# A square root in eight VectorE passes in place of ten: a 12-bit code, then the rest times a corrected reciprocal root

## What was changed

Before, the root of `b` (two float32 rows at a time) is put together from a float16 head `sh16`, a short step `x1` of 16 bits, and a last rest; ten passes per row, and ScalarE squares `sh16` and, after four more passes, `x1`. After, the head is an integer code `root_code` in 16 bits; the rest `b - code^2` is multiplied by `y0 * (1.5 - (b + code^2) * y0^2)`, a Newton step on the reciprocal root, and added to the code; eight passes per row. ScalarE squares the code and, right behind it and without a wait for VectorE, `y0`. ScalarE's slot 6 now stands behind both squares, where it stood between the two before. The number of steps in VectorE's counted chain stays 40 to a pair.

```diff
-        sh16 = (others[:, :, :, :].rearrange("p f c w -> p (f c w)").bitcast(F16)[:, 0:2 * CH * W]
-                .rearrange("p (f c w) -> p f c w", f=2, c=CH))
+        root_code = (others[:, :, :, :].rearrange("p f c w -> p (f c w)").bitcast(I16)[:, 0:2 * CH * W]
+                     .rearrange("p (f c w) -> p f c w", f=2, c=CH))
...
                     y0, b = tmp[f][3:5]
                     dve.wait_ge(halfrecip, n2 + f + 1)
                     dve.wait_ge(rows_done, n2 + f + 1)
-                    stt(sh16[:, f], b, 2.0, y0, ALU.mult, ALU.mult).then_inc(root16, 1)
+                    stt(root_code[:, f], b, 2.0, y0, ALU.mult, ALU.mult).then_inc(root16, 1)
                 slot(6)
                 for f in F:
-                    rsq, b = tmp[f][0], tmp[f][4]
+                    rest, b = tmp[f][0], tmp[f][4]
                     dve.wait_ge(root16sq, n2 + f + 1)
-                    u(tt(rsq, b, rsq, ALU.subtract))
-                for f in F:
-                    rsq, b, mx, y0, x1 = tmp[f][0:5]
+                    u(tt(rest, b, rest, ALU.subtract))
+                for f in F:
+                    rest, b = tmp[f][0], tmp[f][4]
+                    u(stt(b, b, 2.0, rest, ALU.mult, ALU.subtract))
+                slot(7)
+                for f in F:
+                    b, ysq = tmp[f][4], tmp[f][6]
+                    dve.wait_ge(halfrecipsq, n2 + f + 1)
+                    u(stt(b, b, -1.0, ysq, ALU.mult, ALU.mult))
+                for f in F:
+                    y0, b = tmp[f][3:5]
+                    u(stt(y0, b, 1.5, y0, ALU.add, ALU.mult))
+                for f in F:
+                    rest, b, mx, y0 = tmp[f][0:4]
+                    u(tt(rest, rest, y0, ALU.mult))
+                for f in F:
+                    rest = tmp[f][0]
+                    u(tt(rest, root_code[:, f], rest, ALU.add))
+                slot(8)
+                for f in F:
+                    root, b, mx = tmp[f][0:3]
+                    u(stt(h9[:, bass.ds(2 * i + f, 1), :], root[:, 0:1, :], 1.0 / GRID, mx[:, 0:1, :], ALU.mult, ALU.mult))
+                for f in F:
+                    root, b, mx = tmp[f][0:3]
                     u.row(f)
-                    stt(short(x1), rsq, STEP, y0, ALU.mult, ALU.mult).then_inc(rstep, 1)
-                for f in F:
-                    x1, t = tmp[f][4], tmp[f][6]
-                    dve.wait_ge(rstep, n2 + f + 1)
-                    u(stt(t, short(x1), 2.0 / STEP, sh16[:, f], ALU.mult, ALU.mult))
-                for f in F:
-                    rsq, t = tmp[f][0], tmp[f][6]
-                    u.row(f)
-                    tt(rsq, rsq, t, ALU.subtract).then_inc(root_rest, 1)
-                slot(7)
-                for f in F:
-                    rsq, xsq = tmp[f][0], tmp[f][6]
-                    dve.wait_ge(rstepsq, n2 + f + 1)
-                    u(tt(rsq, rsq, xsq, ALU.subtract))
-                for f in F:
-                    x1, s1 = tmp[f][4], tmp[f][6]
-                    u(stt(s1, short(x1), 1.0 / STEP, sh16[:, f], ALU.mult, ALU.add))
-                for f in F:
-                    rsq, b, mx, y0 = tmp[f][0:4]
-                    u(tt(rsq, rsq, y0, ALU.mult))
-                for f in F:
-                    rsq, s1 = tmp[f][0], tmp[f][6]
-                    u(tt(rsq, s1, rsq, ALU.add))
-                slot(8)
-                for f in F:
-                    rsq, b, mx = tmp[f][0:3]
-                    u(stt(h9[:, bass.ds(2 * i + f, 1), :], rsq[:, 0:1, :], 1.0 / GRID, mx[:, 0:1, :], ALU.mult, ALU.mult))
-                for f in F:
-                    rsq, b, mx = tmp[f][0:3]
-                    u.row(f)
-                    stt(others[:, f], rsq[:, 1:CH, :], 1.0 / GRID, mx[:, 1:CH, :], ALU.mult, ALU.mult).then_inc(hypots, 1)
+                    stt(others[:, f], root[:, 1:CH, :], 1.0 / GRID, mx[:, 1:CH, :], ALU.mult, ALU.mult).then_inc(hypots, 1)
                 dve.wait_ge(hypots, n2 + 2)
...
                     s.activation(y0, b, ACT.Abs_reciprocal_sqrt, scale=4.0).then_inc(halfrecip, 1)
                 slot(5)
                 for f in F:
-                    rsq = tmp[f][0]
+                    rest = tmp[f][0]
                     act.wait_ge(root16, n2 + f + 1)
-                    s.activation(rsq, sh16[:, f], ACT.Square).then_inc(root16sq, 1)
+                    s.activation(rest, root_code[:, f], ACT.Square).then_inc(root16sq, 1)
+                for f in F:
+                    y0, ysq = tmp[f][3], tmp[f][6]
+                    s.activation(ysq, y0, ACT.Square).then_inc(halfrecipsq, 1)
                 slot(6)
-                for f in F:
-                    x1, xsq = tmp[f][4], tmp[f][6]
-                    act.wait_ge(root_rest, n2 + f + 1)
-                    s.activation(xsq, short(x1), ACT.Square, scale=1.0 / STEP).then_inc(rstepsq, 1)
                 slot(7)
                 slot(8)
                 slot(9)
```

More of the change, by code:

```diff
@@ L65 @@
 GRID = 2.0 ** 11
-STEP = 2.0 ** 12
 ROUND = 1.5 * 2.0 ** 23
@@ L377, in tower_kernel @@
         gx_sums = [sem("gx_sums_0"), sem("gx_sums_1")]
-        backs_out = sem("backs_out"); fronts_out = sem("fronts_out"); root_rest = sem("root_rest")
+        backs_out = sem("backs_out"); fronts_out = sem("fronts_out")
         maxima = sem("maxima"); recips = sem("recips")
@@ L383, in tower_kernel @@
         root16 = sem("root16"); root16sq = sem("root16sq")
-        rstep = sem("rstep"); rstepsq = sem("rstepsq")
+        halfrecipsq = sem("halfrecipsq")
         root_in = sem("root_in"); root_seed = sem("root_seed")
```

## The program it belongs to

```python
x = x                                   # (16, 3, 256, 256)
Ix = dwconv(x, kx); Iy = dwconv(x, ky)  # 3x3 Sobel, per channel
G = hypot(Ix, Iy)
h = sum(G, axis=1)                      # 16 images of 256 rows x 256
h = concat([cls_tok, h], axis=1)        # 257 tokens of 256
h = h + attn(layernorm(h))              # 27 tokens of largest norm are the queries, 16 heads
h = h + ffn(layernorm(h))               # quantized 256->1024, conv of 3 taps, silu, quantized 1024->256
```

## Baseline

| What | Value |
|---|---|
| time, median of 3 runs | 1442.15 us (1441.89 to 1443.86) |
| span of the profiled execution | 1445.4 us |
| VectorE (DVE) busy | 1279.4 us (89%) |
| TensorE (PE) busy | 805.6 us (56%) |
| ScalarE (ACT) busy | 739.5 us (51%) |
| GpSimd (POOL) busy | 202.6 us (14%) |
| chain that ended last | VectorE 44%, TensorE 14%, DMA 10%, ScalarE 10%, issue 6% |

### Profiler output for the unedited kernel

How to read it: one execution, slowest core, us unless ns; L and a number is a source line. 1 busy time by engine, 2 the same in 40 slices (tenths; PEclk the granted TensorE clock), 3 DMA queues, 4 the chain that set the end, 5 groups by cost and what they waited for, 6 DMA issues and landing times.

```text
span 1445.4 us, 11062 instructions
## 1 busy us (share of the span) xinstructions
PE 805.6 (56%) x3316; PEld 636.9 (44%) x3316; DVE 1279.4 (89%) x1962; ACT 739.5 (51%) x1319; POOL 202.6 (14%) x244
## 2 busy tenths in 40 slices
PE   3573400257648764357648773356648774389664
PEld 1341200146437553245536563245536563267553
DVE  7999999899999989989999989989999998812586
ACT  2212324257486764257476765247476864233682
POOL 0011002003213113003223113003222110000000
PEclk8876755677779886577768885567768886587676
DMA  8001504319446518118455617208364410100001
GB/s 215 1 15 15 114 11 78 53 22 164 73 77 103 109 27 142 36 20 152 74 91 91 121 15 140 50 8 132 49 104 79 67 15 30 30 0 1 0 1 29
DMA packets 56367, 92.31 MB, mean 64 GB/s; under 512 B 8643, under 2 KB 37491, under 8 KB 55795
## 3 DMA queue, kind: packets, MB, share of 16 engines
q0 software_dynamic: 41664, 64.50, 27.3%
q1 hardware_dynamic: 14066, 26.31, 7.7%
q10 hardware_dynamic: 576, 0.79, 0.3%
HBM read 22.84 MB, written 4.25 MB: 19 GB/s over the span
## 4 chain that ended last, share of the span: by engine, by line
DVE 44%; PE 14%; DMA 10%; ACT 10%; issue 6%; POOL 0%; DVEq 0%; ACTq 0%
DVE arena L614 16%; DVE arena L617 14%; DMA arena<-nrows_mem 4%; DMA arena<-img 3%; PE psum L1809 2%; DVE arena L984 2%; ACT arena L1447 2%; PE psum L1824 2%; PE psum L1936 2%; DMA arena<-h 2%; DMA arena<-zT 2%; ACT arena L1307 2%; DVE red L630 1%; DVE arena L611 1%; DVE arena L1098 1%
## 5 line engine op out<-in xcount | busy, mean ns | idle before, releaser
L614 DVE TENSOR_TENSOR arena<-arena 128x768 f32<-128x768 f32 (+2 forms) x496 | 455.4, 968 | 13.0 <-ACT arena L1366 11.6
L617 DVE SCALAR_TENSOR_TENSOR arena<-arena 128x768 f32<-128x768 f32 (+2 forms) x224 | 201.5, 949 | 0.1
L1824 PE MATMUL psum<-zT,w1q 128*128 128x257 f32 x512 | 141.9, 417 | 11.0 <-ACT zT L1619 7.3
L1824 PEld LDWEIGHTS psum<-zT,w1q 128*128 128x128 f32 x512 | 107.6, 211 | 31.6 <-issue 8.8
L1809 PE MATMUL psum<-gpad,win 128*128 128x257 f32 x288 | 86.7, 445 | 35.3 <-ACT gpad L1461 35.2
L590 POOL DMA_DIRECT2D h<-others x60 | 51.5, 859 | 384.0 <-DVE others L617 304.8
L1399 ACT ACTIVATE arena<-arena 128x768 f32<-128x768 int16 x32 | 27.0, 844 | 136.3 <-DVE arena L617 135.9
L1809 PEld LDWEIGHTS psum<-gpad,win 128*128 128x128 f32 x288 | 63.6, 225 | 51.2 <-ACT gpad L1461 38.9
L984 DVE TENSOR_REDUCE arena<-arena 128x288 f32<-128x2304 f32 (+1 forms) x17 | 65.2, 3867 | 11.3 <-ACT arena L1448 11.1
L1307 ACT ACTIVATE arena<-arena 128x256 f32<-128x256 f32 x65 | 23.5, 410 | 95.3 <-DVE arena L617 67.0
L1809 PE MATMUL psum<-gpad,onehotT 128*128 128x257 f32 x216 | 56.5, 405 | 23.5 <-ACT gpad L1461 23.5
(11 more groups left out here) (259 smaller groups left out, 2118.0 us busy)
## 6 DMA issues: line engine op xcount, KB each, us to landing
arena<-img POOLq DMA_DIRECT2D x42, 384.0 KB, 7.6
arena<-nrows_mem POOLq DMA_DIRECT2D x42, 384.0 KB, 8.3
img<-x SPq DMA_DIRECT2D x84, 129.0 KB, 4.0
arena<-arena POOLq DMA_DIRECT2D x21, 384.0 KB, 8.4
h<-others POOLq DMA_DIRECT2D x60, 128.0 KB, 2.7
arena<-zT POOLq DMA_DIRECT2D x12, 384.0 KB, 8.6
out<-out SPq DMA_DIRECT2D x16, 256.0 KB
img<-x SPq DMA_DIRECT2D x48, 64.5 KB, 4.4
```

The source lines that it names most:

```text
L614: return v.tensor_tensor(o, a, b, op)
L617: return v.scalar_tensor_tensor(out=o, in0=a, scalar=s, in1=b, op0=op0, op1=op1)
L1824: ins = mm(bank[:, 0:S], w1q[:, k, t * P:(t + 1) * P], zT[:, k, b, :], start=(k == 0), stop=(k == DT - 1))
```

## Timing with the edit

Run time went down by 2.8%.

The changed kernel takes 1403.17 us (median of 4 runs, 1399.62 to 1404.55) against 1443.01 us before (4 runs): a ratio of 0.972, 95% interval 0.9706 to 0.9734, or 39.8 us less. VectorE lost 55.5 us of busy time (1279.4 to 1223.9), so some 16 us of it did not reach the end.

What follows compares the result with a forecast made beforehand. VectorE was taken as busy almost all the time but not alone in setting the pace. Of 55.7 us removed, 13.9 (group 0) plus 14 (4.7 per group in three) gave 28 us off: 1414 us, range 1401 to 1429.

Steps and rivals of the forecast that it cites:

- the term for the silu: Behind pair 3, groups 1 to 3: ScalarE, no longer held by a square, finishes the silu sooner; 3.0 us per group.
- Group 0 comes off in full: Group 0's four pairs run on VectorE without a wait, so all 4 x 3.5 = 13.9 us come off.
- The passes saved ahead of a handover that the gradient DMAs end buy nothing: Groups 1 to 3, pairs 1 to 2 and 2 to 3: gradient DMA lands last, so nothing is counted.
- The half: Pair 0 to 1, groups 1 to 3: ScalarE was held by attention's transposes, which move up; half granted, 1.7 us.
- the hold: ScalarE's square at L1415, held 3.0 us before the change, ahead of the silu behind pair 3.
- Nothing from the maxima to the next group's start: From the last maximum behind the silu to the next group's pair 0: forecast gain 0.
- Denser passes crowd the DMAs into each other, over 3 us at each handover: Nine handovers between pairs each stretch over 3 us, ending near 1446 us; chance of slower by over 0.2%: 0.02.
- The end of the program: The last group's attention and feed-forward, claimed to gain nothing.

## Afterwards

### Why the prediction was right on the way and short on the size

The kernel became 39.8 us faster (1443.0 to 1403.2 us). The main cause is the two VectorE passes taken from each of 32 rows, 55.5 us of VectorE's busy time, of which a part was lost in waits for the gradients' DMAs. With the eight passes alone and ScalarE's old order the kernel took 1406.9 us, 37.2 us less than the kernel before on the same chip (1444.1); with ten passes and ScalarE's new order alone it took 1429.9 us, 14.2 us less. The two overlap, because either one brings the silu, and with it VectorE's last maxima of a group, sooner.

The forecast was 28 us less, 1414 us. The measured time lies 2.2 us inside the lower end of its range, and the traces put the missing 11 us in two places: 9.1 us in the term for the silu and 2.4 us in a stretch forecast to gain nothing.

- **Group 0 comes off in full: right.** The forecast was 13.9 us, because VectorE's root passes wait for nothing there; the start of group 1 moved by 13.7 us.
- **The passes saved ahead of a handover that the gradient DMAs end buy nothing: right.** In groups 1 to 3 the next pair of rows starts only when its gradients have landed. The forecast gave pairs 1 to 2 and 2 to 3 nothing and pair 0 to 1 half of 3.5 us, 5.1 us in all; the traces show 5.2 us. Pair 0 to 1 gained 2.1, 2.7 and 1.4 us, until the absolute values there waited for the DMA too, and the other six handovers lost 0.1 to 0.2 us each. The half was a guess that came out near, not a price that was worked out. VectorE's wait for the absolute values grew from 18.6 to 41.5 us. With the two passes put back in pairs 1 and 2 alone, 21 us of work, the kernel took 1401.2 us and that wait fell to 20.1 us.
- **The silu comes 3 us sooner per group because ScalarE's second square no longer waits for VectorE: right mechanism, a term of 9 us that measured 18.1 us.** This is the step that failed. I put the price of the hold at its own 3.0 us of wait. The third image's silu did come 3.3 us sooner, but the hold also lengthened a standstill of TensorE from 1.48 to 4.63 us, and the matmuls behind it ran at a mean granted clock of 0.59: 7.16 us for three runs that take 4.06 us at 1.00. That second 3 us per group belongs to the same wait. With idle matmuls in the standstill of the kernel before, these runs took 3.95 us and the kernel 10.8 us less, of which its trace shows 4.3 us between pair 3 and the last maxima. VectorE's 3.5 us saved in pair 3 could all be used once the silu came 6 us sooner, and 2.6 us of its older wait of 3.7 us went as well (1.1 us left). The new place of the square was not needed for this: with eight passes and the old order VectorE is done before ScalarE asks, the square does not wait in pair 3, and the same stretch was 17.0 us shorter in three groups.
- **Nothing from the maxima to the next group's start: 2.4 us were there.** VectorE's wait at pair 0 of groups 2 and 3 fell from 3.2 us to 1.3 and 1.4 us. In group 2 TensorE's first values' matmuls ahead of it took 1.89 us, before 3.12 us. Why they ran faster was not tried. The saved passes are not needed for it: with ten passes and the new order the wait was 1.7 us in group 2 and 3.0 us in group 3, and with the idle matmuls in the kernel before it was 1.7 and 1.8 us.
- **Denser passes crowd the DMAs into each other, over 3 us at each handover: did not happen.** No handover grew by more than 0.2 us, and the median from issue to landing of the gradients' sums is 7.6 to 8.6 us on both pages.

The end of the program, the last group's attention and feed-forward, was forecast to gain nothing. It took 250.9 us in the trace before and 242.6 us in the trace of the changed kernel. But with the passes put back in pairs 1 and 2, or ScalarE's old order kept, it took 250.7 and 250.8 us, and with ten passes and the new order, or idle matmuls in the kernel before, 247.5 and 244.7 us: a spread that goes neither with the passes nor with the order. TensorE's same 709 instructions were busy 154.1 us there before and 145.5 us after. Why it spreads was not tried.

### What to carry to other kernels

Count a saved pass by where the next wait ends: between the start of a transfer chain and its consumer it was worth nothing here (21 us of passes put back left the time as it was), and in a stretch that VectorE ran without waits it was worth its full pitch, the time from one start to the next (0.87 us, not the 0.95 us that one instruction lasts). When an engine's program order puts a wait for a busy engine ahead of other work, price the whole chain behind it: here 3.0 us of wait on ScalarE cost 6 us at the silu, because TensorE behind it stood still and lost its clock. Moving one small instruction ahead of that work was worth 14 us with no pass saved; with the passes saved it was worth at most some 4 us (1406.9 to 1403.2), which is not clear of the noise, because the wait was gone already.

### What the runs showed of the hardware

TensorE's clock was the surprise. After 4.63 us without a matmul the granted clock was 0.59 over the next 7.5 us, that is mostly the 1.2 GHz level, and six matmuls took 2.94 us; after a standstill of 1.48 us it was 1.00 (2.4 GHz) and they took 1.57 us; with the standstill filled by idle matmuls it was 1.00 and they took 1.46 us. The Trainium skill's page "TensorE: Matmul & The Clock Gate", section "Loop structure matters more than you think", gives a long DMA wait between every matmul as the bad case, after which they run cold; these traces agree, with ScalarE in the place of the DMA.

The length of a standstill does not decide alone. In group 3 of the kernel with eight passes and ScalarE's old order six matmuls took 1.57 us after 3.67 us without a matmul, at a granted clock of 1.00, and 2.94 us after 2.42 us, at 0.50:

```profile
1084.51 1.57 PE L1801 MATMUL psum<-gpad,win 128*128 128x257 f32 x6 [3.67 <-ACT gpad L1453]
...
1124.00 2.94 PE L1801 MATMUL psum<-gpad,win 128*128 128x257 f32 x6 [2.42 <-ACT gpad L1453]
```
